# GpSimd makes four of a tile's fifteen rows, VectorE's plain rows take a second tensor from PSUM, and the ring has seven slots

**Profile.** The page is one execution under the profiler, slowest core; times in us unless marked ns, Lnnn a source line. Parts: engine busy times, 40 slices in busy tenths (PEclk is TensorE's granted clock), DMA queues, the critical chain, the costliest instruction groups (busy, mean ns, idle before and its releaser), DMA issues. The chain is left out here.

```text
span 8324.7 us, 244412 instructions
## 1 busy us (share of the span) xinstructions
PE 8114.0 (97%) x108456; PEld 3999.8 (48%) x108456; DVE 7931.1 (95%) x6907; ACT 7711.0 (93%) x3712; POOL 39.7 (0%) x36
## 2 busy tenths in 40 slices
PE   8699999999999999999999999999999999999999
PEld 3344445444464445444464445554454444654443
DVE  4699999999999999999999999999999999999984
ACT  2599999999999999999999999999999999999986
POOL 1000000000000000000000000000000000000000
PEclk8799999999999999999999999999999999999999
DMA  4310101001010100101010010101001010100000
GB/s 125 109 25 2 25 2 26 2 2 25 2 25 2 25 2 2 25 2 25 2 26 2 2 25 2 25 2 25 2 2 25 2 25 2 26 2 2 2 20 8
DMA packets 150391, 142.52 MB, mean 17 GB/s; under 512 B 115384, under 2 KB 121528, under 8 KB 148776
## 3 DMA queue, kind: packets, MB, share of 16 engines
q1 hardware_dynamic: 135711, 105.19, 5.5%
q10 hardware_dynamic: 13584, 21.06, 0.9%
HBM read 84.15 MB, written 42.05 MB: 15 GB/s over the span
## 5 line engine op out<-in xcount | busy, mean ns | idle before, releaser
L921 ACT ACTIVATE ring<-qx,xs 128x3000 f32<-128x3000 f32 x2624 | 7162.0, 2790 | 265.3 <-PE sc L868 261.5
L868 PE MATMUL sc<-ring,window 128*32 128x375 f32 x90112 | 7311.4, 479 | 86.8 <-DVE ring L959 86.6
L868 PEld LDWEIGHTS sc<-ring,window 128*32 128x32 f32 x90112 | 3424.7, 110 | 3689.3 <-issue 2751.4
L1016 DVE TENSOR_SCALAR ring<-qx,xs 128x3000 f32<-128x3000 f32 x2624 | 4705.7, 1829 | 5.3 <-PE sc L868 5.1
L959 DVE SCALAR_TENSOR_TENSOR ring<-qx,xs,ring 128x3000 f32<-128x3000 f32 x384 | 1283.9, 3343 | 13.6
L956 DVE TENSOR_SCALAR ring<-qx,xs,ratio 128x750 f32<-128x750 f32 x1536 | 924.8, 665 | 22.1 <-PE sc L868 11.9
L988 DVE STREAM_TRANSPOSE exts<-ex 128x768 f32<-128x768 f32 x385 | 373.6, 970 | 0.6
L949 DVE COPY sc<-kept 128x750 f32<-128x750 f32 x385 | 359.9, 935 | 0.0
L829 PEld LDWEIGHTS acc<-exts,vf 128*32 128x32 f32 x12480 | 295.1, 110 | 108.1 <-issue 94.4
L905 ACT ACTIVATE ex<-sc,kx 128x750 f32<-128x750 f32 x385 | 333.5, 866 | 6.6 <-PE sc L868 6.6
L815 PE MATMUL acc<-ex,vb 128*32 128x376 f32 x3088 | 324.3, 478 | 1.5 <-DVE ex L975 1.5
(11 more groups left out here) (171 smaller groups left out, 917.1 us busy)
## 6 DMA issues: line engine op xcount, KB each, us to landing
qx<-scratch_qk SPq DMA_DIRECT2D x240, 187.5 KB
scratch_v<-exts SPq DMA_DIRECT2D x17, 960.0 KB, 9.3
scratch_qk<-qx ACTq DMA_DIRECT2D x32, 375.0 KB, 6.1
vb<-scratch_v SPq DMA_DIRECT2D x240, 46.0 KB
vf<-scratch_v SPq DMA_DIRECT2D x120, 88.0 KB
scratch_v<-qx SPq DMA_DIRECT2D x4, 960.0 KB, 6.5
scratch_v<-qx ACTq DMA_DIRECT2D x4, 960.0 KB, 9.0
qx<-scratch_qk ACTq DMA_DIRECT2D x16, 187.5 KB
```

What stands on the lines that cost most here:

```text
L868: mm = pe.matmul(bank[32 * j:32 * j + 32, h, 0:HALF], window[:, min(part, 1), HALF_NH * g + j, QUADS - 1 - quad:QUADS + 31 - quad], ring[: ...
L921: act.activation(flat(ring[:, k % RING, :, :]), flat(qx[g][:, part, :, :]), ACT.Abs, bias=xs[g][:, 1, part, c:c + 1], scale=0.5).then_inc( ...
L1016: vec.tensor_scalar(flat(ring[:, k % RING, :, :]), flat(qx[g][:, part, :, :]), xs[g][:, 0, part, c:c + 1], xs[g][:, 1, part, c:c + 1], ALU ...
```

**Old kernel.**

- time, median of 2 runs: 8317.43 us (8315.06 to 8319.81)
- span of the profiled execution: 8324.7 us
- TensorE matmul busy: 8114.0 us (97%)
- VectorE busy: 7931.1 us (95%)
- ScalarE busy: 7711.0 us (93%)
- GpSimd busy: 39.7 us (0%)
- first and last copy of starting scores into `sc`: 314.7 and 8056.1 us
- granted TensorE clock, 400 to 8000 us: 1.00

**Task.**

```python
def _l1_scores(q, k):
    scale = 1.0 / np.sqrt(q.shape[-1]).astype(np.float32)
    q_sbhw = q.transpose(1, 0, 2, 3)
    def one_query(qs):
        return -jnp.sum(jnp.abs(qs[:, None, :, :] - k), axis=-1) * scale
    s = jax.lax.map(one_query, q_sbhw)
    return s.transpose(1, 0, 2, 3)
...
k = x[:, :, None, :] * wk[None, None]
a = _l1_scores(q, k)
a = jnp.concatenate([a, jnp.zeros((b, 1, t, h), a.dtype)], axis=1)
a = jax.nn.softmax(a, axis=1)[:, :t]
bf = jnp.einsum('bsdh,bshw->bdhw', a, vf)
bb = jnp.einsum('bdsh,bshw->bdhw', a, vb)
```

**Modification.**

- A row's maker is now fixed by its place: for each of the quads 1 to 7, part 0 is ScalarE's, and part 1 is GpSimd's for odd quads and VectorE's for even ones. So a full tile has seven rows of ScalarE, four of GpSimd, three of VectorE and the merged one. Before, VectorE had seven plain rows.
- GpSimd's row is max(min(q, 3e38), x). VectorE's plain row is max(q, x) + 0, as a two-tensor instruction whose second tensor is one zero in PSUM, read for every element; in the last tile of a pair it is a tensor_scalar with a constant 0.
- The -0.5 x that VectorE's plain rows had is not added any more. `sums` adds it, with 36 instead of 8 small matmuls per pair. VectorE no longer waits for `halves_made` at the start of a pair.
- The ring has 7 slots instead of 6. `scale` and the transpose `turn` are due one row later, and `a_made` is two semaphores, one for each parity.

```diff
-RING = 6
-ACT_NUM, ACT_DEN = 7, 16
+RING = 7
+BIG = 3.0e38
...
 def steps(t):
 
-    one = [(0, 2)] if merged(t) else [(0, 0), (0, 1)]
-    return one + [(i, part) for i in range(1, quads(t)) for part in range(2)]
...
+    one = [(0, 2, "V")]
+    for i in range(1, quads(t)):
+        one += [(i, 0, "A"), (i, 1, "P" if i % 2 else "V")]
+    return one
...
+def taken_by_max(i):
+
+    return (0, 1) if i == 0 else (1,)
...
-        EXP_AT, FILL_AT, Z_AT, RZ_AT, A_AT, EXT_AT, KEEP_AT = 6, 8, 8, 8, 10, 12, 14
+        EXP_AT, FILL_AT, Z_AT, RZ_AT, A_AT, EXT_AT, KEEP_AT = 6, 8, 8, 8, 11, 13, 14
...
                     for j in range(HALF_NH):
-                        for part in range(2):
-                            mm = pe.matmul(kept[32 * j:32 * j + 32, 0, KX:KX + NT],
-                                           window[:, part, HALF_NH * g + j, QUADS - 1:QUADS + 31],
-                                           xs[g][:, 0, part, 0:QUARTER:QUADS], start=(part == 0), stop=(part == 1),
-                                           skip_group_check=True)
+                        for quad in range(QUADS):
+                            for part in taken_by_max(quad):
+                                cols = -(-(QUARTER - quad) // QUADS)
+                                mm = pe.matmul(kept[32 * j:32 * j + 32, 0, KX:KX + cols],
+                                               window[:, part, HALF_NH * g + j, QUADS - 1 - quad:QUADS + 31 - quad],
+                                               xs[g][:, 0, part, quad:QUARTER:QUADS], start=(quad == 0 and part == 0),
+                                               stop=(quad == QUADS - 1), skip_group_check=True)
...
+            @block.gpsimd
+            def _(pool):
+                for n in range(NPAIR):
+                    g = n % 2
+                    pool.wait_ge(pair_in[g], (n // 2 + 1) * (16 * NLOADS))
+                    for t in range(NT):
+                        for i, (quad, part, who) in enumerate(steps(t)):
+                            k = first_step(t) + i
+                            c = QUADS * t + quad
+                            if who == "P":
+                                pool.wait_ge(ring_free, n * TURN + (k + 1))
+                                pool.tensor_scalar(flat(ring[:, k % RING, :, :]), flat(qx[g][:, part, :, :]),
+                                                   BIG, xs[g][:, 0, part, c:c + 1],
+                                                   ALU.min, ALU.max).then_inc(made_pool, 1)
...
                     vec.wait_ge(pair_in[g], b * (16 * NLOADS) + 16 * NLOADS)
-                    vec.wait_ge(halves_made, n + 1)
...
-                            if not scalar_step(quad, part):
+                            if who == "V":
                                 vec.wait_ge(ring_free, n * TURN + (k + 1))
                             if part == 2:
                                 both(n, g, t)
-                            elif not scalar_step(quad, part):
+                            elif who == "V" and t == NT - 1:
                                 vec.tensor_scalar(flat(ring[:, k % RING, :, :]), flat(qx[g][:, part, :, :]),
-                                                  xs[g][:, 0, part, c:c + 1], xs[g][:, 1, part, c:c + 1],
-                                                  ALU.max, ALU.add).then_inc(made_vec, 1)
+                                                  xs[g][:, 0, part, c:c + 1], 0.0, ALU.max, ALU.add).then_inc(made_vec, 1)
+                            elif who == "V":
+                                vec.scalar_tensor_tensor(flat(ring[:, k % RING, :, :]), flat(qx[g][:, part, :, :]),
+                                                         xs[g][:, 0, part, c:c + 1],
+                                                         kept[:, 0, 511:512].to_broadcast([128, HALF_NH * L]),
+                                                         ALU.max, ALU.add).then_inc(made_vec, 1)
```

More of the change, by code:

```diff
@@ L55, in reversed_half, with made_before @@
     return bass.AP(a.tensor, a.offset, [list(a.ap[0]), [-HALF, 2], [-1, HALF]])
-def on_scalar(i, part):
-    k = 2 * i + part
-    return (k + 1) * ACT_NUM // ACT_DEN > k * ACT_NUM // ACT_DEN
 def quads(t):
     return LQUADS if t == NT - 1 else QUADS
-def merged(t):
-    return True
 def steps(t):
-    one = [(0, 2)] if merged(t) else [(0, 0), (0, 1)]
-    return one + [(i, part) for i in range(1, quads(t)) for part in range(2)]
-def scalar_step(i, part):
-    return part < 2 and on_scalar(i, part)
+    one = [(0, 2, "V")]
+    for i in range(1, quads(t)):
+        one += [(i, 0, "A"), (i, 1, "P" if i % 2 else "V")]
+    return one
 def first_step(t):
     return sum(len(steps(u)) for u in range(t))
-def made_before(t, k, scalar):
-    return sum(scalar_step(*step) == scalar for u in range(t) for step in steps(u)) \
-        + sum(scalar_step(*step) == scalar for step in steps(t)[:k])
+def made_before(t, k, maker):
+    return sum(who == maker for u in range(t) for _, _, who in steps(u)) + sum(who == maker for _, _, who in steps(t)[:k])
+def taken_by_max(i):
+    return (0, 1) if i == 0 else (1,)
 STEPS = first_step(NT)
@@ L742, in phase_attend @@
         made_act = semaphore(ctx, "made_act")
+        made_pool = semaphore(ctx, "made_pool")
+        zero_bank = semaphore(ctx, "zero_bank")
         ring_free = semaphore(ctx, "ring_free")
@@ L748, in phase_attend @@
         rz_made = semaphore(ctx, "rz_made")
-        a_made = semaphore(ctx, "a_made")
+        a_made = [semaphore(ctx, f"a_made{k}") for k in range(2)]
         ext_made = semaphore(ctx, "ext_made")
@@ L754, in phase_attend @@
         NPAIR = 2 * B
-        NA = made_before(NT - 1, STEPS, True)
-        NV = STEPS - NA
-        NM = sum(merged(t) for t in range(NT))
+        NA, NV, NP = (made_before(NT - 1, STEPS, who) for who in "AVP")
         KX = 400
-        EXP_AT, FILL_AT, Z_AT, RZ_AT, A_AT, EXT_AT, KEEP_AT = 6, 8, 8, 8, 10, 12, 14
+        EXP_AT, FILL_AT, Z_AT, RZ_AT, A_AT, EXT_AT, KEEP_AT = 6, 8, 8, 8, 11, 13, 14
         BACK_AT, FORWARD_AT = 2, 5
@@ L764, in rows, with scaled @@
             return len(steps(t))
-        def merges_before(t):
-            return sum(merged(u) for u in range(t))
         def due(place, i, t):
             return i == min(place, rows(t) - 1)
+        def scaled(n, u):
+            return n * (NT // 2) + ((u + 2) // 2 + 1)
         def flat(buf):
@@ L782, in _ @@
                 sp.sem_inc(ex_made, 1)
-                sp.sem_inc(a_made, 1)
+                sp.sem_inc(a_made[0], 1)
                 sp.sem_inc(o_kept, 1)
@@ L806, in _, with back @@
             def _(pe):
-                def back(T, g, t, b):
-                    pe.wait_ge(a_made, T + 3)
+                def back(n, u, g, t, b):
+                    pe.wait_ge(a_made[u % 2], scaled(n, u))
                     if t == 0:
@@ L843, in sums @@
                     for j in range(HALF_NH):
-                        for part in range(2):
-                            mm = pe.matmul(kept[32 * j:32 * j + 32, 0, KX:KX + NT],
-                                           window[:, part, HALF_NH * g + j, QUADS - 1:QUADS + 31],
-                                           xs[g][:, 0, part, 0:QUARTER:QUADS], start=(part == 0), stop=(part == 1),
-                                           skip_group_check=True)
+                        for quad in range(QUADS):
[5 more added lines that the diff above has]
+                                               stop=(quad == QUADS - 1), skip_group_check=True)
                     mm.then_inc(sums_made, 1)
                 def tile(n, g, t, b):
-                    T = n * NT + t
                     bank = sc[t % 2]
-                    pe.wait_ge(bank_set, T + 1)
+                    pe.wait_ge(bank_set, n * NT + (t + 1))
                     if t == NT - 1:
@@ L859, in tile @@
                         sums(1 - g, b + g)
-                    for i, (quad, part) in enumerate(steps(t)):
-                        if scalar_step(quad, part):
-                            pe.wait_ge(made_act, n * NA + made_before(t, i + 1, True))
+                    for i, (quad, part, who) in enumerate(steps(t)):
+                        if who == "A":
+                            pe.wait_ge(made_act, n * NA + made_before(t, i + 1, "A"))
+                        elif who == "P":
+                            pe.wait_ge(made_pool, n * NP + made_before(t, i + 1, "P"))
                         else:
-                            pe.wait_ge(made_vec, n * NV + made_before(t, i + 1, False))
+                            pe.wait_ge(made_vec, n * NV + made_before(t, i + 1, "V"))
                         slot = (first_step(t) + i) % RING
@@ L874, in tile @@
                             if t >= 2:
-                                back(T - 2, g, t - 2, b)
+                                back(n, t - 2, g, t - 2, b)
                             else:
-                                back(T - 2, 1 - g, NT - 2 + t, b)
```

(26 more changed lines are left out.)

**Outcome.** Slower: a run takes 14.9% more time than it did.

The changed kernel takes 9553.43 us (two runs, 9551.96 to 9554.9) where the kernel before takes 8317.43 us: a ratio of 1.1485, 95% interval 1.1466 to 1.1503. It is 1,236 us slower. The range of the prediction ended at 8,650 us.

What follows compares the result with a forecast made beforehand. The prediction took TensorE to bound the attention stage, with 86.8 us idle before its score matmuls. From 8,317 us it took 77 for stalls and added 16 for sums: 8,256 us, range 8,225 to 8,650.

Steps and rivals of the forecast that it cites:

- TensorE bounds the stage and 86.8 us are the most to win: Attention stage: TensorE's score matmuls are busy 7,311 us, idle 86.8 us before them; about 1% is the most to gain.
- VectorE's plain rows go from 12.8 to 10.0 us a tile: VectorE, full tile: seven plain rows of 1.83 us become three two-tensor rows of 3.34 us, so its load falls.
- GpSimd's row costs about 2.68 us, as its cast: GpSimd, full tile: four rows at the rate of its one-input cast of 3,000 elements take 10.7 of 20.6 us.
- The rival in which it costs like the two-input addition: GpSimd's rows take 6.5 us each, 26.0 us a tile; GpSimd becomes the bound, about 10,340 us; no separate chance given.
- The milder rival: GpSimd and VectorE hold each other up on SBUF, each tile losing a microsecond: about 8,650 us; no separate chance given.
- The stall at a change of pair nearly goes, 16 x 4.8 = 77 us: TensorE at a change of pair of heads: most of its 4.98 us wait goes at 16 changes, saving about 77 us.
- The larger sums cost 16 us: TensorE's sums: 28 more small matmuls a pair, 56 more records at about 1 us, cost 16 us in all.

**Why the prediction was wrong.**

It forecast 8,256 us, a gain of under 1%; the kernel takes 9,553 us, 15% more than 8,317.

**The main cause.** GpSimd's rows, and those instructions of VectorE that take one tensor in the fast form or two tensors from SBUF, can't run at once; the later one waits for the end of the other. With GpSimd's instructions cut to one element, and all else as in the changed kernel, it took 8,328 us: 1,225 of the 1,236 us go with them. The collision falls on VectorE's merged row, the one that TensorE waits for: its four multiplied maxima went from 665 to 1,475 ns each. With those maxima and the softmax scaling in a form that alone is slower but collides with nothing (990 and 1,015 ns), the kernel took 8,803 us, 751 us less. Most of what was left is the merged row's last instruction with its two SBUF inputs, which took 4,591 ns in that run, and 3,344 ns where GpSimd had no rows.

**The second loss.** TensorE stands still about 2.08 us in a tile, and behind 229 of 352 such standstills its next three rows take about 5.7 us instead of 3.97; the granted clock over one such stretch was 0.70. Idle time before the score matmuls rose from 87 to 833 us, their busy time from 7,311 to 7,749 us: 746 and 438 us, 1,184 of the 1,236. With matmuls that nobody needs put into the standstill the kernel took 9,203 us, 350 us less, and the three rows were back at 4.00 us; so about 350 us are the clock's. The Trainium skill (TensorE: Matmul & The Clock Gate, section "What's actually happening") has the same two rates, half rate after idleness and full rate in work, and the trace agrees with that: 1.00 inside the tile, 0.70 over the 5.7 us behind the standstill.

**Step by step.**

- *TensorE bounds the stage and 86.8 us are the most to win.* Right for the kernel before. It also meant that any new wait on TensorE's path is paid in full, in nearly every one of the 24 tiles of a pair; the prediction weighed only the gain so.
- *VectorE's plain rows go from 12.8 to 10.0 us a tile.* The size was right (3.33 us each), the conclusion wrong: VectorE's sum of durations was no measure of its time, as the others were taken at their durations without GpSimd beside them. This is the step that failed: the sum of the forecast has no term for what VectorE's untouched instructions, those of the merged row above all, wait for GpSimd. The four maxima alone added 4 x 0.81 = 3.2 us a tile, the scaling 1.3.
- *GpSimd's row costs about 2.68 us, as its cast.* Right: 2.76 us alone. The rival in which it costs like the two-input addition, with 10,340 us, didn't come about. GpSimd is busy 53% of the span; its load never was the danger.
- *The milder rival, that GpSimd and VectorE hold each other up by a microsecond a tile, 8,650 us.* The right mechanism, mis-sized: the tile lost (9,553 - 8,330) / 375.5 = 3.3 us, against the rest of the change alone, which took 8,330 us. (A microsecond in each tile is 375 us, so 8,632 us from the forecast or 8,692 from the kernel before, and not 8,650.) Two things were left out. A VectorE instruction of 0.7 us can wait nearly all of a 2.76 us row, so the wait has the other's length and not its own. And the clock adds 1.7 us behind about two in three of the standstills of 2.1 us; together that is 3.2 us a tile.
- *The stall at a change of pair nearly goes, 16 x 4.8 = 77 us.* It did not, and the term was too large from the start: it took one stall of 4.98 us for all. In the kernel before there are 15, of which eight are 2.4 us, 53 us together. Without GpSimd's rows and without the PSUM operand, the rest of the change took 8,330 us, and all 15 stalls were 3.80 us, 57 us together. VectorE no longer waited for the halves, but 4.76 us for a free slot. The idle time that did go, 23 us on balance, lay inside the pairs.
- *The larger sums cost 16 us.* Measured about 40: 2.9 us at a change of pair instead of 0.43. By the row that the prediction used, 14 records in 0.39 us, 56 more would be 1.6 us and not 1, so 25 us in all; and the 72 records of a change took 40 ns each where these 14 took 28.

What the PSUM operand is worth was shown as well: with the plain rows in the fast form the kernel took 9,569 us, the same within 0.2%. It does keep the plain rows from colliding (3,332 ns, as forecast, where the fast form then took 2,669 instead of 1,774 without GpSimd), but they weren't what TensorE waited for.

**What to carry to other kernels.**

Before work is moved to GpSimd, list every VectorE instruction that will run beside it, not only the moved one. In this kernel each fast one-tensor instruction on SBUF and each one with two SBUF inputs could wait for the whole of a GpSimd instruction, and the short ones in front of the consumer lost most. Here forms that cost 50 to 65% more alone (990 ns instead of 665, 1,015 instead of 613) were worth 751 us. And where TensorE is the bound, price a new standstill with the rows at the lower clock that follow it, and compare the late maker's time from free slot to full slot (9.6 us in the run with the plain rows in the fast form) with the work that the ring still holds (7.5 us there), rather than its load with the tile.

**What was not expected of the hardware.**

- With GpSimd's instruction cut to one element a partition its mean was 922 ns, but that is two things: 1,152 of the 1,504 lasted under 300 ns, and the 319 that began during the merged row's last instruction, of 3.34 us, took 3.31 to 3.40 us. So even a tiny instruction waited there until the VectorE instruction in front of it had ended.
- Standstills of about 1.0 us, with the maxima and the scaling in the slower forms, were followed by three rows in about 4.0 us in all of 352 tiles. Standstills of 2.05 to 2.11 us, in the changed kernel, were followed by about 5.7 us in 229 tiles and by 4.0 us in 123.
- Without GpSimd's rows and with six slots TensorE loses 0.25 us in a tile and the page books it as busy: 20.67 us between two tiles' same matmuls in the middle of a pair, with the same instructions and the same clock of 1.00 as the 20.42 us with seven. Only the distance between starts showed it.
